# A recurrent mixer with gated FFN on one core: the last 96 FFN features unpacked, and the end of the stage reordered on three engines

**Profiler page.** The page is one execution under the profiler, slowest core; times in us unless marked ns, Lnnn a source line. Parts: engine busy times, 40 slices in busy tenths (PEclk is TensorE's granted clock), DMA queues, the critical chain, the costliest instruction groups (busy, mean ns, idle before and its releaser), DMA issues.

```text
span 447.0 us, 12443 instructions
## 1 busy us (share of the span) xinstructions
PE 406.7 (91%) x5204; PEld 260.9 (58%) x5204; DVE 360.8 (81%) x507; ACT 328.3 (73%) x631; POOL 252.9 (57%) x281
## 2 busy tenths in 40 slices
PE   8625799998899989998999989997999999999887
PEld 3212577367653877447753867456763677458645
DVE  6788969888688979888988989887797789854833
ACT  2599969779787779779897779778597786856231
POOL 5272960697317881498517881498515761398250
PEclk9956969999899989999999999998899999999999
DMA  5104301402132032400332032400204021400301
GB/s 192 48 9 108 84 7 53 94 1 69 39 77 65 1 97 59 94 3 25 85 79 63 0 98 59 95 0 25 80 4 96 2 80 27 95 1 4 96 2 47
DMA packets 34136, 24.18 MB, mean 54 GB/s; under 512 B 4640, under 2 KB 29472, under 8 KB 34080
## 3 DMA queue, kind: packets, MB, share of 16 engines
q1 hardware_dynamic: 34080, 23.38, 20.2%
HBM read 10.00 MB, written 4.19 MB: 32 GB/s over the span
## 4 chain that ended last, share of the span: by engine, by line
PE 48%; DVE 22%; ACT 12%; issue 10%; POOL 5%; SPq 1%; DMA 1%; DVEq 0%; POOLq 0%; ACTq 0%
PE W L620 10%; PE W L583 7%; PE W L555 6%; PE W L491 4%; DVE u L1277 3%; PE W L627 3%; PE Y L605 3%; PE W L597 3%; DVE bst L1227 3%; DVE bc L1366 3%; DVE u L1306 2%; PE W L720 2%; ACT hnx L957 2%; ACT L1019 2%; DVE kk L1470 2%
## 5 line engine op out<-in xcount | busy, mean ns | idle before, releaser
L379 POOL TENSOR_TENSOR hst<-hst,mhalf 128x4 f32<-128x4 f32 x16 | 17.2, 1075 | 93.2 <-ACT hnx L957 93.2
L1277 DVE SCALAR_TENSOR_TENSOR u<-W,col,u 128x1018 f32<-128x1018 f32 (+2 forms) x48 | 61.3, 1277 | 0.9
L620 PE MATMUL W<-hnT,wgu 128*128 128x512 f32 x112 | 54.7, 610 | 0.2
L1288 DVE TENSOR_TENSOR gs<-W,row 128x1024 f32<-128x1024 f32 x32 | 38.5, 1221 | 17.8 <-PE W L555 17.5
L491 PE MATMUL W<-xrT,win 128*128 128x512 f32 x96 | 49.9, 633 | 3.1 <-DVE qm L1477 3.1
L555 PE MATMUL W<-qcb,kc 32*32 32x96 f32 (+3 forms) x2048 | 35.8, 245 | 9.4 <-ACT uT L951 6.4
L555 PEld LDWEIGHTS W<-qcb,kc 32*32 32x32 f32 x2048 | 29.9, 108 | 15.7 <-issue 14.5
L583 PE MATMUL W<-gs,uT 128*64 128x128 f32 x512 | 38.9, 300 | 0.1
L1426 DVE TENSOR_TENSOR ff<-sg,W 128x1024 f32<-128x1024 f32 (+1 forms) x21 | 23.7, 1129 | 16.3 <-PE W L620 8.6
L448 POOL TENSOR_TENSOR ke<-kc,rt 128x1024 f32<-128x1024 f32 x8 | 15.8, 1971 | 36.0 <-issue 25.8
L583 PEld LDWEIGHTS W<-gs,uT 128*64 128x64 f32 x512 | 30.8, 149 | 3.9 <-issue 1.1
(11 more groups left out here) (213 smaller groups left out, 1067.5 us busy)
## 6 DMA issues: line engine op xcount, KB each, us to landing
xa<-in_x SPq DMA_DIRECT2D x8, 512.0 KB, 4.0
kc<-kk SPq DMA_DIRECT2D x32, 128.0 KB, 2.4
qf<-qq SPq DMA_DIRECT2D x32, 128.0 KB, 2.4
xf<-in_x SPq DMA_DIRECT2D x8, 512.0 KB, 5.5
out<-res SPq DMA_DIRECT2D x15, 256.0 KB, 2.9
rt<-rx SPq DMA_DIRECT2D x32, 24.0 KB, 2.1
row<-in_rows SPq DMA_DIRECT2D x1, 384.0 KB, 4.3
wgu<-in_w_gu SPq DMA_DIRECT2D x1, 352.0 KB, 3.5
```

Of the source, the lines that this page charges most:

```text
L620: return mm(W[0:w, SEQ * b:SEQ * b + SEQ], wgu[:, which, P * f:P * f + w], hnT[:, SEQ * b:SEQ * b + SEQ], start=True, stop=True)
L1277: V.scalar_tensor_tensor(uv, W[:].rearrange("p (b t) -> p b t", b=BP)[:, :, 0:SEQ - sh], c(C_CW + TAPS * c_ + i), uv, ALU.mult, ALU.add).t ...
L1288: V.tensor_tensor(gs[:, 2 * c_:2 * c_ + 2, :].rearrange("p e (c t) -> p (e c) t", t=P), chunks((W1, W2)[c_][:]), mask2, ALU.mult).then_inc ...
```

**Old kernel.**

- time, median of 3 runs: 451.2 us (450.57 to 451.57)
- profiled execution's own time: 448.81 us
- its span: 447.0 us
- PE / DVE / ACT / POOL busy: 406.7 / 360.8 / 328.3 / 252.9 us
- PE / DVE / ACT / POOL share of the span: 91% / 81% / 73% / 57%
- mean granted TensorE clock: 0.954 of full speed
- chain that ended last, by engine: PE 48%, DVE 22%, ACT 12%, issue 10%, POOL 5%

**Task.**

```python
x = L0_attn_x                                   # (16, 512, 128)
xn = _layernorm(x)
s = block(xn)                                   # mixer + gated FFN, below
g = _silu(quantised_matmul(xn, weight_q, weight_scale) + bias)   # int8, scale per token
return x + s * g

def block(x):
    h = x + _mixer(_rmsnorm(x, norm1_w), ...)
    hn = _rmsnorm(h, norm2_w)
    ffn = silu(hn @ gate_w.T) * (hn @ up_w.T) @ down_w.T         # FFN = 352 = 128 + 128 + 96
    return h + ffn

def _mixer(x, ...):
    z, xBC, dt_raw = split(x @ in_proj_w.T, [256, 544])          # 256 | 256 + 16 + 16 | 4 heads
    y = conv_b + sum(shifted(xBC, k) * conv_w[:, k] for k in range(4))
    u, Bm, Cm = split(silu(y), [256, 272])
    Bm, Cm = Bm / (norm(Bm) + EPS), Cm / (norm(Cm) + EPS)
    dt = softplus(dt_raw + dt_bias)
    A = exp(A_log)
    # per token, head and state, with w and ys carried:
    #   S = 1 / (1 + dt^2 A);  w = S (w - dt A ys + dt B u);  ys = ys + dt w;  o = ys . C
    out = (o + D * u) * silu(z)
    return out @ out_proj_w.T
```

**Patch.** Part 2 of gate, up and silu is done like the others, as 96 partitions of 1,024 columns; down's third part is one product of 96 rows for each of eight chunks, and its repeated weights go. ScalarE does front's tap before the silu of the second half of u. VectorE does the token maxima and front before the token statistics, and the steps dt before the residual additions. The result of pair k - 1 is stored, and the tokens xf of pair k loaded, in the middle of stage k, behind the transfers of keys and queries, instead of at the end of stage k - 1 and the start of stage k.

```diff
@@ sync, stage @@
-                if has_cur(k):
-                    reused(sp_, res_ready, 2 * k)
-                    sp_.dma_start(xf[:], tokens(x_t, k)).then_inc(xf_in, SEM_DMA)
                 if has_next(k):
...
-                if has_cur(k):
+                if not has_cur(k):
+                    load_x(k + 3)
+                    return
+                if not has_next(k):
+                    sp_.wait_ge(yg_ready, 4 * k + 2)
+                if not isinstance(k, int) or k > 0:
                     for b in range(BP):
-                        if not has_next(k) and b:
...
-                        sp_.wait_ge(res_ready, 2 * k + b + 1)
-                        sp_.dma_start(tokens(out_t, k, CB * b, CB), res[:, CB * b:CB * b + CB]).then_inc(out_done, SEM_DMA)
+                        sp_.wait_ge(res_ready, 2 * k - 1 + b)
+                        sp_.dma_start(tokens(out_t, k - 1, CB * b, CB), res[:, CB * b:CB * b + CB]).then_inc(out_done, SEM_DMA)
+                sp_.dma_start(xf[:], tokens(x_t, k)).then_inc(xf_in, SEM_DMA)
+                if not has_next(k):
+                    for i, (first, n_) in enumerate(((0, CB), (CB, CB // 2), (CB + CB // 2, CB // 2))):
+                        sp_.wait_ge(res_ready, 2 * k + 1 + i)
+                        sp_.dma_start(tokens(out_t, k, first, n_), res[:, first:first + n_]).then_inc(out_done, SEM_DMA)
@@ tensor @@
-            def gate_up_rest(W, which):
-                for b in range(BP):
-                    mm(W[64 * b:64 * b + 64, 0:SEQ], wgu[:, which, 2 * P:2 * P + 64], hnT[:, SEQ * b:SEQ * b + SEQ],
-                       start=True, stop=True)
-                for q in range(4):
-                    i_ = mm(W[32 * q:32 * q + 32, SEQ:REST], wgu[:, which, 2 * P + 64:NF], hnT[:, SEQ // 2 * q:SEQ // 2 * q + SEQ // 2],
-                            start=True, stop=True)
-                i_.then_inc(gu_mm, 1)
...
-                if f == 2:
-                    gate_up_rest(W, which)
-                    return
...
             def down_rest(k):
-                for i in range(CB):
-                    for b in range(BP):
-                        r, j = slice(64 * b, 64 * b + 64), CB * b + i
-                        mm(W0[:, P * j:P * j + P], ff[r, 2, P * i:P * i + P], wd[r, 3, :], start=False, stop=True,
-                           skip_group_check=True)
-                for i in range(CB):
-                    if i == CB // 2:
-                        pe.wait_ge(rest_mm, k + 1)
-                    for b in range(BP):
-                        r, j = slice(32 * (2 * b + i // 2), 32 * (2 * b + i // 2) + 32), CB * b + i
-                        t0 = SEQ + P * (i % 2)
-                        i_ = mm(W0[:, P * j:P * j + P], ff[r, 2, t0:t0 + P], wd[r, 4, :], start=False, stop=True,
-                                skip_group_check=True)
-                    if i == CB // 2 - 1:
-                        i_.then_inc(rest_mm, 1)
-                i_.then_inc(down_mm, 2)
+                for j in range(NT):
+                    i_ = mm(W0[:, P * j:P * j + P], ff[0:FT[2], 2, P * j:P * j + P], wd[0:FT[2], 2, :], start=False, stop=True,
+                            skip_group_check=True)
+                    if j % CB == CB - 1:
+                        i_.then_inc(down_mm, 1)
@@ scalar, stage @@
-                    if f == 2:
-                        A(sg[:, 0:REST], W0[:, 0:REST], ACT.Silu).then_inc(gsilu, 1)
-                    else:
-                        A(sg[0:w, :], W0[0:w, :], ACT.Silu).then_inc(gsilu, 1)
+                    A(sg[0:w, :], W0[0:w, :], ACT.Silu).then_inc(gsilu, 1)
...
                     front_tokens(k + 2, par, (X, Y))
-                    silu_u(n, nxt, 1)
                     place_own_queries(n)
                     front_tap(k + 2)
+                    silu_u(n, nxt, 1)
                     silu_g(k)
                     silu_bc(k + 2)
                     softplus(k + 2)
@@ vector, stage @@
-                    cols_ = REST if f == 2 else T
-                    V.tensor_tensor(ff[:, f, 0:cols_], sg[:, 0:cols_], W2[:, 0:cols_], ALU.mult).then_inc(ff_ready, 1)
+                    V.tensor_tensor(ff[0:w, f, :], sg[0:w, :], W2[0:w, :], ALU.mult).then_inc(ff_ready, 1)
...
+                if has_norm(k):
+                    token_maxima(k + 2)
+                    front(k + 2)
                 if has_load(k):
                     token_stats(k + 3)
                 if has_norm(k):
-                    token_maxima(k + 2)
-                if has_norm(k):
-                    front(k + 2)
                     token_scales(k + 2)
                     quantise(k + 2)
+                    steps(k + 2)
                 add_down(k, 0)
                 add_down(k, 1)
                 if has_norm(k):
-                    steps(k + 2)
                     round_quantised(k + 2)
                 mask_scores(n, 0, 0)
```

More of the change, by code:

```diff
@@ L37 @@
 FT = [128, 128, 96]
-REST = SEQ + SEQ // 2
 SUB = 32
@@ L89, in build @@
         wo = sb("wo", [P, 2, P])
-        wd = sb("wd", [P, 5, P])
+        wd = sb("wd", [P, 3, P])
         wq8 = sb("wq8", [P, P // 4], I32)
@@ L199, in build @@
         (keT_mm, keT_ready, g_mm, gs_ready, within_mm, ku_mm, state, o_mm, skip_added, yg_ready, out_mm, h_ready,
-         h_sq, h_rstd, hn_ready, hnT_mm, hnT_ready, gu_mm, gsilu, ff_ready, down_mm, rest_mm,
+         h_sq, h_rstd, hn_ready, hnT_mm, hnT_ready, gu_mm, gsilu, ff_ready, down_mm,
          gq_mm, g_scaled, g_wscaled, g_bias, g_ready, s_ready, sg_done, part_ready, res_ready) = sems(
             "keT_mm keT_ready g_mm gs_ready within_mm ku_mm state o_mm skip_added yg_ready out_mm h_ready "
-            "h_sq h_rstd hn_ready hnT_mm hnT_ready gu_mm gsilu ff_ready down_mm rest_mm "
+            "h_sq h_rstd hn_ready hnT_mm hnT_ready gu_mm gsilu ff_ready down_mm "
             "gq_mm g_scaled g_wscaled g_bias g_ready s_ready sg_done part_ready res_ready")
@@ L295, in stage @@
                     lanes(qf, qq, lambda a, phase: a[:, phase].rearrange("p (c t) -> p c t", t=P), qf_in)
-                    if not has_cur(k):
-                        load_x(k + 3)
-                if has_cur(k):
-                    for b in range(BP):
-                        if not has_next(k) and b:
[L302 to L306, removed]
-                        sp_.wait_ge(res_ready, 2 * k + b + 1)
-                        sp_.dma_start(tokens(out_t, k, CB * b, CB), res[:, CB * b:CB * b + CB]).then_inc(out_done, SEM_DMA)
+                if not has_cur(k):
[4 more added lines that the diff above has]
+                if not isinstance(k, int) or k > 0:
+                    for b in range(BP):
+                        sp_.wait_ge(res_ready, 2 * k - 1 + b)
[5 more added lines that the diff above has]
+                        sp_.dma_start(tokens(out_t, k, first, n_), res[:, first:first + n_]).then_inc(out_done, SEM_DMA)
             stages(stage)
@@ L1581 @@
     w_out = np.ascontiguousarray(v["a_out_proj_w"].T.reshape(2, P, P).transpose(1, 0, 2))
-    w_down = np.zeros((P, 5, P), f)
+    w_down = np.zeros((P, 3, P), f)
     for i, n in enumerate(FT):
         w_down[:n, i] = v["a_down_w"].T[P * i:P * i + n]
-    w_down[:, 3] = np.tile(w_down[0:64, 2], (2, 1))
-    w_down[:, 4] = np.tile(w_down[64:96, 2], (4, 1))
     w_q = np.ascontiguousarray(v["f_weight_q"].T).view(np.int32)
```

**Outcome.** Run time went up by 1.8%.

The kernel after the change took 458.31 us (median of three, 453.68 to 459.74) against 451.2 us (450.57 to 451.57): a ratio of 1.0175, 95% interval 1.0108 to 1.0243. The profiled execution took 459.74 us with a span of 458.0 us. The change made the kernel slower.

A forecast was written before the change was run, and what follows sets the result against it. At the stage's end, TensorE's scores wait on ScalarE behind front, beside a nearly dense VectorE. Six stages gain 3.0 us, the seventh pays 0.5: -2.5 us with some room, predicted 448.3 us, range 445.3 to 451.4.

The forecast's parts named there:

- Step 1: End of each middle stage: 1.64 us of statistics leave front's path; scores come 1.1 us sooner, VectorE's mask 0.44 us.
- Step 2: Middle stages: about 0.5 us gained per stage, between 0.44 and 1.1; six stages with this front give 3.0 us.
- Step 3: End of stage: residual additions, now later on VectorE, hold up GpSimd's result and its next decays; 455.1 us, slower 0.14.
- strongest way to the other side: VectorE becomes the bound, additions delay GpSimd, 0.55 us is paid in seven stages with nothing won: 455.1 us; slower 0.14.
- Step 4: Unpacking part 2: gate and up cost 0.28 us more, the product into ff 0.27; the seventh stage only pays, about 0.5.
- Step 5: Stores and token loading, put in mid stage: no engine waits for them now, so they were priced at nothing.

The follow-up runs named there:

- the pair with part 2 packed: The whole change with part 2 packed as before, token statistics ahead of front in one and behind it in the other: 455.04 and 455.09 us, before 450.07.

**Why the prediction was wrong.**

**The outcome.** Forecast were 448.3 us, 2.9 faster, in a range of 445.3 to 451.4; measured were 458.31 us against 451.2, and 453.46 against 449.18 in a second comparison. (Executions spread with TensorE's granted clock; "at equal clock" below means read off a straight line through 117 executions, 2.9 us for each 0.01 of clock, with an offset for each kernel.) At equal clock the change costs 4.9 us (3.8 to 6.0). The main cause is the reordering at the end of the stage, through GpSimd: its result for the finished pair and its differences for the next decays come late. In a stage at full clock, ScalarE's exponential of the decays starts 9.22 us behind VectorE's first mask instead of 6.14, TensorE waits 1.57 us for what ScalarE does behind it, and the stage takes 51.84 us instead of 49.80. Over the whole trace ScalarE waits 26.5 us for these differences instead of 9.6, and TensorE 10.8 us for ScalarE instead of 0. With only the statistics behind front and front's tap ahead of u's silu, all else as before, the kernel was already 3.2 us (2.2 to 4.3) slower at equal clock, and TensorE waited 10.3 us. Two more kernels took the factors out of the way and left the rest of the change alone: the whole change with GpSimd's norm factors alone moved behind the decays lost 3.2 us instead of 4.9 (difference 1.8, 0.4 to 3.1), with TensorE's wait down to 5.2 us; the whole change with the statistics alone put back lost 2.2 us (difference 2.7, 1.3 to 4.1). So part of the way through GpSimd is shown by experiment; the rest is read from the traces.

**Step 1, right in direction: the end of the stage gets shorter.** The prediction took 1.64 us of token statistics out from ahead of front, put 0.55 us of unpacking against it, and expected the evacuation of u and the scores 1.1 us sooner and the mask 0.44 us sooner. Counted from the product into ff of part 2, behind the 0.28 us of TensorE, that is 1.37 and 0.72 us. The scores came 0.87 us sooner (12.12 to 11.25 us) and the mask 0.76 us (13.45 to 12.69). The sum counted this gain in six stages; only five end with token statistics, since the last stage with a front has no pair left to load.

**Step 2, wrong: the gain was taken as the stage's gain.** The sum looked at TensorE, ScalarE and VectorE and gave GpSimd, busy 57% of the span, no term. But moving the statistics moves everything that is made of them. They feed 5 us of GpSimd's norm factors, which stand ahead of the result and of the next decays in GpSimd's fixed order. Before, these filled time in which GpSimd waited for the residual addition; after, the first of them could start only when the late statistics were done (210.15 us), VectorE had done both residual additions by 213.75 us, and the result began only at 215.00, when the factors had ended. A slack of 1.39 us ahead of the decays was all that the order held, and the delay was larger. In place of 0.5 us won, the stage at full clock became 2.0 us longer.

**Step 3, named but not priced: the additions hold up GpSimd.** The prediction's strongest way to the other side, at 455.1 us with a chance of slower of 0.14, was that the residual additions, now behind statistics, quantising and softplus, hold up GpSimd's result and its next decays. Its 3.9 us are the unpacking in seven stages; the hold-up itself has no term. With part 2 packed and the statistics back in place, so that only tap, steps and transfers stayed changed, the kernel took 455.04 us against 450.07 (2.8 us at equal clock, 1.5 to 4.1), and its trace shows this wait: 2.76 us of GpSimd for the addition instead of 0.71, and 3.5 us of ScalarE for the decays instead of 1.3. The two delays overlap and do not add up: at equal clock late statistics and early tap alone cost 3.2 us, this rest alone 2.8, and both together, with part 2 packed, 3.8. The mechanism was seen and called unlikely; GpSimd's order, followed for one stage in the trace, would have priced it.

**Step 4, an upper bound in work, incomplete in effect: the unpacking.** It was priced at 0.55 us in each of seven stages, 3.9 us if nothing hides it. At equal clock the unpacking alone cost 1.2 us (-0.1 to 2.4): it is in good part hidden. Yet the kernel with the unpacking alone was 1.029 times as long (1.016 to 1.042), since its executions had a mean granted clock of 0.923 instead of 0.953. In the whole change the clock was 0.951, so there this costs little, 0.002 of clock or about 0.5 us by the line. Why the unpacked kernel falls to the lower clock more often with the old orders than with the new ones is open.

**Step 5, not tested by itself: the transfers priced at nothing.** No wait of the traces ends on the moved stores or the loading of xf, but no run moved them alone; nor were the tap and the steps dt run one by one. GpSimd's wait for the transferred queries was longer in the two traces of the change (6.6 and 6.2 us in sum, 4.6 before), but it was 6.2 and 6.0 us with the unpacking alone, transfers unmoved, and 4.4 to 5.0 us with part 2 packed and the transfers moved. That the loss with the statistics ahead of front comes from the steps dt, which make the additions wait for softplus, is read from the trace only.

**What stays open.** How the loss divides between late factors and late additions: since the two delays overlap, there may be no fixed division, and the pair with part 2 packed differs by only 1.0 us (-0.6 to 2.5). The kernel with the factors moved has a median equal to before (450.96 beside 451.31), but this was luck in the clock, 0.961 against 0.953. The comparison of middle stages at full clock has only one such stage of before; before's six stages from the first update of the state to the start of the last full stage took 51.6 us each on average, at clocks from 0.91 to 1.00, so the 49.5 us given for a middle stage hold only at full clock. And of the 7.1 us first measured, part is clock: in the two profiles 3.2 us of the 11 us of span arose at the start, in the same instructions, at a clock of 0.84 and 0.75.

**What to carry to other kernels.**

When an instruction is moved on one engine, follow what is made of it on every other engine, through that engine's fixed order, to the next thing that someone waits for; an engine busy 57% of the time can have its slack at exactly the wrong place (here 1.39 us ahead of the decays). A gain read to the end of a stage is a gain only if the next stage's first waits come sooner too: compare the distance from one marker to the same marker a stage later, in stretches at full clock. Where executions of one kernel spread by 4% with the granted clock, compare them at equal clock and use every execution on record, or a change of 1% is decided by luck: here the medians 450.96 and 451.31 us looked like a full cure where 3.2 us were left.

**What the runs showed of the hardware.**

- The span of the kernel before goes with TensorE's mean granted clock, from 439.7 us at 0.969 to 458.7 us at 0.929; over all kernels it is 2.9 us for each 0.01. The stream up to the first state update ran in 55.31 us at 0.84 and 58.52 us at 0.75. In 25 to 30 us, where TensorE was busy for only 1.01 us of the five, the clock was 0.50 before and 0.57 after, and in 30 to 35 us it was 0.50 (1.2 GHz) in both; in 40 to 45 us, where the work for the second pair is on the path, it was still at 0.50 in the profile of after and back at 0.93 in that of before.
- VectorE's scan of the decays (516 columns) takes 1.21 us alone (before, 212.66 us) and 2.08 us beside GpSimd's addition for the result (215.00 to 216.27 us, in the kernel with part 2 packed and the statistics back). The Trainium skill, GPSIMD Engine Reference, section Specifications, says that GpSimd shares its SBUF interfaces with VectorE and contends with VectorE instructions that have two SBUF inputs; this scan has two (resets and lgx), and the trace agrees. So an operation that is moved in time can change its own length: of the delays above, 0.87 us is such a stretch.
